# Attention on two banks inside the feed-forward, a norm and query moved into it, and scores ahead of values for batch 1

### Which function is being tuned?

```python
x = x + L0_attn(layernorm(x))                   # gated linear attention
x = x + L0_xattn(ctx, ctx, layernorm(x), mask)
x = x + L0_ffn(layernorm(x))                    # 8 experts, top 2, all experts computed
x = x + L1_attn(layernorm(x))
x = x + L1_xattn(layernorm(x), ctx, ctx, mask)
x = x + L1_ffn(layernorm(x))                    # 8 experts, capacity 80 slots

def L1_attn(x):                                 # one head of 128, softmax over the whole matrix
    q, k, v = x @ Wq + bq, x @ Wk + bk, x @ Wv + bv
    scores = where(causal, q @ k.T / sqrt(128), -1e30)
    e = exp(scores - max(scores, axis=(-2, -1)))
    return (e / sum(e, axis=(-2, -1))) @ v
def L0_ffn(x):
    c = softmax_of_top_2(x @ Wr + br)           # weight of each expert
    return sum_e c[e] * ((silu(x @ W1[e]) * (x @ W3[e])) @ W2[e])
```

### What does the change do?

For batch 0 the attention's parts go to banks 5 and 6 in turn, two parts to a place, so that all of it ends earlier in the feed-forward. The norm `LN_X1` of batch 0 and the cross-attention's query of batch 0, which stood behind the feed-forward, are put inside its last unit and ahead of its last down-projection. For batch 1 TensorE issues query, keys, the three score blocks and then the values, on banks 5, 6, 4, 5, 6 and 7. The norm `LN_X1` of batch 1 stands behind the first third of a tile's transposes instead of ahead of the tile before's last third, and the query of batch 1 one transpose later.

```diff
-A_BANK = ((5, 5, 5, 5, 5, 5, 5), (5, 6, 4, 5, 6, 4, 6))
+A_BANK = ((5, 6, 5, 6, 5, 6, 5), (5, 6, 7, 4, 5, 6, 6))
 # ScalarE, cross(l)
-                        if i == 3:
-                            ln_out(LN_X1, 1)
                     if 2 <= i <= NT:
                         turned_probs(l, i - 2, 2)
                     if 1 <= i <= NT:
                         turned_probs(l, i - 1, 0)
+                        if (l, i) == (1, TPB - 1):
+                            ln_out(LN_X1, 1)
+                        turned_probs(l, i - 1, 1)
                         if i == TPB - 1:
                             query(l, 1)
-                        turned_probs(l, i - 1, 1)
 # ScalarE, feed-forward
                     if (i, u % C0) == (E0 + 2, 0):
                         attention(0, 0)
+                        attention(0, 1)
                     if (i, u % C0) == (E0 + 2, 1):
-                        attention(0, 1)
+                        attention(0, 2)
                     if (i, u % C0) == (E0 + 3, 0):
-                        attention(0, 2)
-                    if (i, u % C0) == (E0 + 3, 1):
                         attention(0, 3)
-                    if (i, u % C0) == (E0 + 4, 0):
                         attention(0, 4)
-                    if (i, u % C0) == (E0 + 5, 0):
+                    if (i, u % C0) == (E0 + 4, 1):
                         act.preload_act_table_set("natural_log_exp_and_others")
                         attention(0, 5)
+                    if (i, u % C0) == (E0 + 7, 0):
+                        act.preload_act_table_set("natural_log_exp_and_others")
+                        ln_rstd(LN_X1, 0)
...
             act.preload_act_table_set("natural_log_exp_and_others")
-            ln_rstd(LN_X1, 0)
             ln_out(LN_X1, 0)
             query(1, 0)
 # VectorE, feed-forward
                         if (i, c) == (E0 + 1, 0):
                             ln_norm(LN_ATT, 0, X)
+                        if (i, c) == (E0 + 7, 0):
+                            ln_norm(LN_X1, 0, X)
...
-                if i == E0 + 4:
+                if i == E0 + 3:
                     attention(0, 1)
-                if i == E0 + 7:
-                    ln_norm(LN_X1, 0, X)
+                if i == E0 + 5:
+                    attention(0, 2)
                 if i == E0 + 6:
-                    attention(0, 2)
                     attention(0, 3)
                     dve.wait_ge(s.x_att, 1)
                     ln_moments(LN_X1, 0, X)
 # TensorE, attention(b, part)
                 elif part == 1:
-                    if b == 0:
-                        pe.wait_ge(s.a_q, b + 1)
...
                 elif part == 2:
                     if b == 0:
-                        pe.wait_ge(s.a_k, b + 1)
+                        pe.wait_ge(s.a_q, b + 1)
...
                     if k == 0:
                         pe.wait_ge(s.a_k, b + 1)
-                        if b == 0:
-                            pe.wait_ge(s.av_ready, b + 1)
+                    elif b == 0 and k == 1:
+                        pe.wait_ge(s.av_ready, b + 1)
                     elif b == 0:
-                        pe.wait_ge(s.a_raw, 3 * b + k)
-                    elif k == 2:
-                        pe.wait_ge(s.av_ready, b + 1)
+                        pe.wait_ge(s.a_raw, 1)
 # TensorE, cross(l)
                             ln(LN_ATT, 1)
-                            for part in range(6):
+                            for part in (0, 1, 3, 4, 5, 2):
                                 attention(1, part)
...
-                        if i == 3:
-                            ln(LN_X1, 1)
                     if 2 <= i <= NT:
                         turn(l, i - 2, 2)
...
                         turn(l, i - 1, 0)
+                        if (l, i) == (1, TPB - 1):
+                            ln(LN_X1, 1)
+                        turn(l, i - 1, 1)
                         if i == TPB - 1:
                             query(l, 1)
-                        turn(l, i - 1, 1)
 # TensorE, feed-forward
                         if (i, c) == (E0 + 2, 0):
                             attention(0, 0)
+                            attention(0, 1)
                         if (i, c) == (E0 + 2, 1):
-                            attention(0, 1)
+                            attention(0, 2)
+                            attention(0, 3)
                         if (i, c) == (E0 + 3, 0):
-                            attention(0, 3)
-                        if (i, c) == (E0 + 3, 1):
                             attention(0, 4)
-                        if (i, c) == (E0 + 4, 0):
                             attention(0, 5)
-                        if (i, c) == (E0 + 6, 0):
+                        if (i, c) == (E0 + 5, 1):
                             attention(0, 6)
+                        if (i, c) == (E0 + 7, 1):
+                            ln(LN_X1, 0)
+                if i == len(UNITS):
+                    query(1, 0)
                 if i >= 1:
                     b, e = UNITS[i - 1]
                     pe.wait_ge(s.hid, C0 * i)
...
                     last.then_inc(s.down, 1)
-                if i == E0 + 2:
-                    attention(0, 2)
-            ln(LN_X1, 0)
-            query(1, 0)
             cross(1)
```

### What does the profiler show before the change?

How to read it: one execution, slowest core, us unless ns; L and a number is a source line. 1 busy time by engine, 2 the same in 40 slices (tenths; PEclk the granted TensorE clock), 3 DMA queues, 4 the chain that set the end, 5 groups by cost and what they waited for, 6 DMA issues and landing times.

```text
span 335.0 us, 5636 instructions
## 1 busy us (share of the span) xinstructions
PE 288.0 (86%) x2194; PEld 225.6 (67%) x2199; DVE 193.9 (58%) x527; ACT 137.0 (41%) x245; POOL 59.7 (18%) x74
## 2 busy tenths in 40 slices
PE   2999996689996988999799996876998767899995
PEld 0479873256664667888678884654565544799995
DVE  3218988466764465576643477677576479442322
ACT  2563013148677353252533633564767221321210
POOL 4007981129000100100000001001000147400000
PEclk9999999959999799999999999997999999999999
DMA  7760008000000000000000019100000000000002
GB/s 258 270 288 2 1 2 249 1 4 0 2 0 3 2 0 0 2 1 2 0 0 2 0 30 407 68 2 0 2 0 2 2 1 0 2 0 2 2 0 63
DMA packets 4089, 13.99 MB, mean 42 GB/s; under 512 B 241, under 2 KB 2320, under 8 KB 3680
## 3 DMA queue, kind: packets, MB, share of 16 engines
q1 hardware_dynamic: 2832, 11.18, 8.7%
q0 software_dynamic: 1232, 2.47, 2.6%
HBM read 13.12 MB, written 0.52 MB: 41 GB/s over the span
## 4 chain that ended last, share of the span: by engine, by line
PE 67%; DVE 18%; ACT 7%; issue 6%; DMA 2%; POOL 1%; DVEq 0%; POOLq 0%; ACTq 0%
PE banks L985 58%; PE banks L1202 4%; PE banks L1002 2%; DVE rowmax L853 2%; DVE stats L603 2%; PE banks L1406 2%; DVE N L618 2%; DVE disp L797 2%; DVE region_c L857 2%; DMA half_sb<-in_half 2%; DVE X L918 1%; ACT nT L376 1%; ACT region_c L436 1%; DVE moments L607 1%; DVE amax L811 1%
## 5 line engine op out<-in xcount | busy, mean ns | idle before, releaser
L538 ACT ACTIVATE region_a<-banks 128x512 f32<-128x512 f32 x32 | 19.0, 597 | 44.8 <-PE banks L985 44.8
L908 DVE TENSOR_TENSOR region_a<-banks,region_a 128x512 f32<-128x512 f32 x32 | 21.7, 687 | 25.8 <-ACT region_a L538 25.6
L1202 PE MATMUL banks<-early_sb,region_c 128*103 128x128 f32 (+1 forms) x192 | 30.6, 297 | 3.5 <-ACT region_c L436 2.0
L985 PEld LDWEIGHTS banks<-region_b,region_a 128*128 128x128 f32 x256 | 30.8, 192 | 3.5 <-issue 2.4
L985 PE MATMUL banks<-region_b,region_a 128*128 128x128 f32 x256 | 31.3, 275 | 1.8 <-DVE X L918 1.8
L853 DVE TENSOR_REDUCE rowmax<-banks 128x16 f32<-128x1232 f32 x16 | 23.0, 1439 | 16.6 <-PE banks L985 16.4
L985 PE MATMUL banks<-region_a 128*128 128x128 f32 (+2 forms) x236 | 32.3, 287 | 0.0
L1202 PEld LDWEIGHTS banks<-early_sb,region_c 128*103 128x103 f32 (+1 forms) x192 | 24.6, 168 | 10.9 <-issue 4.0
L985 PEld LDWEIGHTS banks<-region_a 128*128 128x128 f32 x236 | 29.5, 191 | 2.5 <-DVE region_a L655 0.6
L985 PE MATMUL banks<-xhi,whi 128*128 128x512 f32 x64 | 27.8, 434 | 1.4 <-DVE region_a L908 1.3
L985 PE MATMUL banks<-xlo,whi 128*128 128x512 f32 x64 | 25.3, 395 | 0.0
(11 more groups left out here) (163 smaller groups left out, 523.5 us busy)
## 6 DMA issues: line engine op xcount, KB each, us to landing
region_e<-in_ffn SPq DMA_DIRECT2D x1, 4096.0 KB, 12.6
region_b<-in_ffn SPq DMA_DIRECT2D x1, 3072.0 KB, 10.0
whi<-in_ffn POOLq DMA_DIRECT2D x1, 2048.0 KB, 8.7
work_sb<-in_work SPq DMA_DIRECT2D x1, 1765.0 KB, 10.8
X<-in_x SPq DMA_DIRECT2D x2, 256.0 KB, 4.3
region_a<-in_glamask SPq DMA_DIRECT2D x1, 512.0 KB, 7.1
out<-X SPq DMA_DIRECT2D x2, 256.0 KB, 2.4
early_sb<-in_early SPq DMA_DIRECT2D x1, 448.5 KB, 3.7
```

The lines of the kernel that those rows point to most:

```text
L538: act.activation(gact[:, u % 2, :], bank[2 * (u % 2)][:, :], ACT.Silu).then_inc(s.act, 1)
L908: dve.tensor_tensor(hid[:, i % 2, c, :], bank[2 * (u % 2) + 1][:, :], gact[:, u % 2, :], ALU.mult).then_inc(s.hid, 1)
L985: return pe.matmul(o, lhsT=l, rhs=r, start=start, stop=stop, **kw)
L1202: last = pe.transpose(bank[4 + n % 2][0:r, k * P:(k + 1) * P], probs[:, g % 2, at:at + r], ident)
```

### How fast was the old version?

| | before |
|---|---|
| time, median of 3 runs | 337.65 us (336.96 to 340.54) |
| the profiled execution's own time | 336.95 us |
| its span in the trace | 335.0 us |
| TensorE (PE) busy | 288.0 us, 86% |
| VectorE (DVE) busy | 193.9 us, 58% |
| ScalarE (ACT) busy | 137.0 us, 41% |
| chain that ended last, share of PE / DVE / ACT | 67% / 18% / 7% |

### Faster or slower?

Run time went up by 3.4%.

| | before | changed |
|---|---|---|
| time, median | 337.3 us (336.88 to 340.54, 4 runs) | 347.59 us (347.57 to 347.64, 4 runs) |
| the profiled execution's own time | 336.95 us | 347.60 us |
| its span | 335.0 us | 345.8 us |
| TensorE / VectorE / ScalarE busy | 288.0 / 193.9 / 137.0 us | 295.5 / 193.9 / 139.7 us |
| chain that ended last, PE / DVE / ACT | 67% / 18% / 7% | 69% / 16% / 7% |

The changed kernel is slower: the ratio is 1.0335, with a 95% interval from 1.0284 to 1.0386. The forecast was 340.1 us (337.0 to 343.0). VectorE's busy time is the same. TensorE is busy 7.5 us longer, although the change gives it no work. That is the first sign that work ran slower and not only later.

A forecast was written before the change was run, and what follows sets the result against it. TensorE was taken to bound the feed-forward, then to alternate with batch 1's chain and VectorE's softmax passes. Terms 2.1 + 2.2 - 1.8 = 2.5 us gave 340.1 us, 8 in 10 between 337.0 and 343.0.

The forecast's parts named there:

- The norm ahead of the last down-projections: End of feed-forward: TensorE idles for normed rows; last down-projection 2.5 us later, batch 1's norm and attention about 2.1 us later.
- Scores ahead of values for batch 1: Batch 1 attention: VectorE adds the values' bias before taking maxima, so maxima and next softmax pass move by 2.2 us.
- The later norm of batch 1: Batch 1: two of three transposes queued behind its norm now run inside the wait for it, giving 1.8 us back.
- Two banks inside the feed-forward: Feed-forward: the earlier attention of batch 0 gains 0.5 us and loses 0.5 us.

### Why was the prediction wrong?

**The measured cause.** The kernel went from 337.3 to 347.59 us. Between the moments of batch 0's attention norm and those of the last norm (the two marks) it lost 10.13 us in the profiles. With the waits of TensorE filled by idle matmuls in both kernels, so that the clock stayed up there, the changed order lost 3.93 us in that stretch. The other 6.20 us are the lower clock: the changed kernel gets 7.53 us back in the stretch when it is filled (117.52 to 109.99), the kernel before 1.33 (107.39 to 106.06). Filling alone, with nothing moved, took the changed kernel to 338.9 us.

Taken stage by stage against its filled form, the changed kernel lost 1.38 us to the clock behind a wait of 2.42 us ahead of batch 1's attention norm, which the change brought in, and 1.62 us behind the wait ahead of the third tile's scores, which grew from 2.21 to 3.39 us. That is 3.00 us behind waits that the change lengthened. Another 3.28 us came behind waits that are as long in the kernel before: 1.60 us in the feed-forward, behind 2.28 us, and 1.68 us ahead of the last norm, behind 1.00 us. Around the later norm of batch 1 it lost 1.25 us, where the kernel before lost 1.33. Before:

```profile
163.84 0.66 PE L1002 MATMUL banks<-early_sb,N 128*128 128x128 f32 x4 [2.28 <-DVE N L618]
164.33 1.95 PE L985 MATMUL banks<-region_b,region_a 128*128 128x128 f32 x16
...
260.50 0.68 PE L985 MATMUL banks<-work_sb,headsT 128*128 128x128 f32 x4 [1.00 <-ACT nT L376]
...
261.91 1.50 PE L985 MATMUL banks<-region_c,vblk 103*32 103x256 f32 x24
```

Changed:

```profile
164.51 0.66 PE L1003 MATMUL banks<-early_sb,N 128*128 128x128 f32 x4 [2.28 <-DVE N L618]
165.01 3.28 PE L986 MATMUL banks<-region_b,region_a 128*128 128x128 f32 x16
...
269.63 0.68 PE L986 MATMUL banks<-work_sb,headsT 128*128 128x128 f32 x4 [1.00 <-ACT nT L376]
...
271.04 2.70 PE L986 MATMUL banks<-region_c,vblk 103*32 103x256 f32 x24
```

With values ahead of scores and the norm behind the feed-forward again, waits unfilled, the kernel took 339.51 us beside 337.03 for the kernel before, and its trace still lost 1.61 and 1.65 us at the same two unchanged places. With these two moves undone and the waits filled, the stretch took 105.40 us instead of 109.99. So the two moves are the main cause: 4.59 us of order and 3.00 of clock behind the waits that they lengthen, 7.6 together. That the change also brings the 3.28 us at the unchanged waits is not shown.

**The norm ahead of the last down-projections: right, somewhat more than forecast.** The prediction said that TensorE would idle for the normed rows ahead of the second-last down-projection, start the last one 2.5 us later, reach the first scores 0.5 us earlier and turn the norm of batch 1 2.1 us later. It did idle 2.31 us there. In the filled kernels, counted from the first mark, the last down-projection is 2.74 us later, the first scores are 0.36 us earlier and the norm of batch 1 is turned 2.23 us later. The first softmax pass comes 2.40 us later: 2.63 from this move, measured against the filled kernel with both moves undone, less 0.23 that the two banks gave back.

**Scores ahead of values for batch 1: right in size.** The prediction put 2.2 us on VectorE's waiting for the values before it takes maxima. From the first softmax pass to the second the filled changed kernel took 10.38 us and the filled kernel before 8.42: 1.96 us.

**The later norm of batch 1: mis-sized.** The prediction gave 1.8 us back for two transposes run inside the wait for that norm. In the filled kernels the stretch from the fourth to the fifth softmax pass fell from 5.40 to 4.96 us: 0.44 us. Two things were overlooked. The rows used for it ran at the lower clock in the kernel before: the norm's transposes took 1.11 us there and 0.66 in the filled kernel, and the eight transposes queued behind them, which the change moves into the wait, 1.71 and 0.88 us from start to start. And with fewer transposes between them, the query waits 0.25 us for the normed rows to leave ScalarE.

**Two banks inside the feed-forward: right.** The prediction set 0.5 us against 0.5. The new wait for the values came (0.42 us). With both moves undone and the waits filled, the second-last down-projection came 0.25 us later than in the filled kernel before, and the first softmax pass 0.23 us earlier, a small gain.

**The step that failed: every duration was taken at the clock of the kernel before.** The sum priced waits as waits alone and so put the lower clock at nothing, where it cost 6.20 us. Behind the longer waits the same work took longer: query and keys of batch 1 3.36 instead of 1.98 us, the weighted values 4.12 instead of 2.50. The second term that failed is the 1.8 us given back by the later norm, 0.44 measured. The corrected sum is 2.40 + 1.96 - 0.44 = 3.92 us of order and 6.20 of clock, 10.1 together. By this estimate order alone, 3.9 us on 337.3, would have stayed inside the range of 337.0 to 343.0 us.

The Trainium skill, "TensorE: Matmul & The Clock Gate", section "HAM oscillation — how this bites in real kernels", tells of a kernel whose array was throttled again in each wait between bursts of matmuls. The trace agrees in kind: granted clocks of 0.50 to 0.56 in busy stretches behind waits, and 1.00 in the same stretches once the waits are filled. It does not show this behind each wait: 2.21 us ahead of the third tile's scores left the clock up in the kernel before.

**What stays open.** Which wait is followed by the lower clock was not settled. A wait of 2.28 us in the feed-forward was followed by it in the changed kernel (the down-projection behind it 3.28 us instead of 1.95), by none in the kernel before, and by it again with both moves undone. With values ahead of scores alone put back the kernel took 346.49 us, scattered from 343.62 to 348.03, and its profiled execution gained nothing between the marks. The same page of the Trainium skill, in "Part 1: The HAM clock gate (the "warmup" mystery)", says that the same kernel can ramp up differently from run to run. The runs agree in kind: of 19 runs of the kernel before, the 8 with a mean granted clock of 0.974 or 0.975 took 333.84 to 338.24 us, the 11 at 0.958 to 0.965 took 338.21 to 343.51. The trace of the kernel before is one at 0.975, so part of the 6.20 us may be the execution compared with; the four runs of the changed kernel stood at 0.939 to 0.952. Whether the changed kernel's four equal times (347.57 to 347.64 us) would scatter as well on more runs was not tried, nor the two moves one at a time with filled waits.

### What carries over to other kernels?

When a change lengthens a wait of TensorE, price the work behind that wait at the lower clock too: here the clock cost more (6.2 us) than the order (3.9 us), though some of it came behind waits that had not grown. Before you subtract durations of a row, look at its granted clock; a row at half clock overstates what moving it can save. To judge an order by itself, fill TensorE's waits in both kernels and compare the time between two marks that both have, since whole times also carry what the clock does in later stages.

### What did the runs show of the hardware?

Waits of 1.0 to 3.4 us in the changed kernel were followed by stretches at 1.2 GHz; in one of them 20 matmuls of the weighted values took 4.12 instead of 2.50 us. Filled with matmuls that nobody reads, the same places kept the clock at 1.00 from 160 us to the last norm in three kernels: the one before, the changed one, and the changed one with both moves undone. The fall is no fixed function of the wait: 2.21 us ahead of the third tile's scores left the clock up in the kernel before, and was followed by 4.63 us for the same weighted values in the changed kernel with values ahead of scores again. The 2.28 us wait in the feed-forward was followed by 1.95 us for the down-projection in the kernel before and by 3.28 us in the changed one.

A later stage fell to the lower clock in filled kernels, with the same code there: from the last norm's moments to the next-to-last addition to `X` the filled kernel before and the filled one with both moves undone took 65.55 us, the filled changed kernel 62.61, and the kernel before without fills 62.41. Whether the fills bring this about is not shown.
